# Local attention with q and k projected straight to head dims on partitions, rotary halves joined by SBUF DMAs, and a tanh gate

## The edit

Projection: one step now makes q alone or k alone for a group of two units (four heads). Its two matmuls per step have the weights stationary and the 512 tokens moving, so the result has head dims on partitions: one PSUM bank holds the first rotary halves of the four heads, the other the second halves. VectorE multiplies both banks by cos and by sin in two operations of 128x1024; GpSimd subtracts and adds, 128x512 each, and writes keys in the order that the scores want. SyncE then issues, for each group, sixteen DMAs of 32 partitions by 512 floats (64 KB) that place the halves in `qkT`. The turning of q and k on TensorE and the two copies out of it are gone. The steps run four units ahead of their use instead of two. q's scale is folded into the weights, which GpSimd rearranges during stage A.

Order: a unit's output product comes one iteration later, both halves of the turned probabilities are copied by ScalarE (before, one by VectorE), the values use PSUM bank 2, VectorE does the norms ahead of the rotary products. The eight `W2C` products move from the last head of stage A to the start of stage B.

End: the gate is a tanh with a halved reciprocal count, and one VectorE operation, in place of exp, an addition, a reciprocal and a product.

```diff
@@ -182,13 +180,14 @@
         o = 0
         xnT, o = part(early, o, [B, N])
         xlnT, o = part(early, o, [B, N])
-        wqk, o = part(early, o, [PAIRS, 2 * P])
+        wqk, o = part(early, o, [2, 2, PAIRS // 2, P])
         wv, o = part(early, o, [PAIRS, P])
         bo, o = part(early, o, [PAIRS, D])
         dead_in_b = o
         GA, o = part(early, o, [HA, D])
         wvT, o = part(early, o, [HA, D])
         after_b = o
+        wqk_in, o = part(early, o, [PAIRS, 2, 2, 2, DH // 2])
         assert o <= EARLY, o
         o = 0
...
         vS, o = part(stage, o, [2, BLK, P])
+        vB, o = part(stage, o, [2, BLK, P])
         assert o <= before_routed, o
         o = routed_weights
-        r1, o = part(stage, o, [2, 2 * BLK, 2, DH])
-        r2, o = part(stage, o, [2, 2 * BLK, 2, DH])
-        rot, o = part(stage, o, [2, BLK, 2 * P])
-        axB, o = part(stage, o, [N])
-        vB, o = part(stage, o, [2, BLK, P])
+        rc, o = part(stage, o, [2, 2, N])
+        rs, o = part(stage, o, [2, 2, N])
+        axB, o = part(stage, STAGE - 2 * N, [2, N])
+        rot, o = part(early, 0, [2, 2, N])
+        qkT, o = part(early, after_b, [2, 2, 2, N])
+        assert o <= EARLY, o
         nmB = sb("nmB", [P, 2, NW])
         rsB = sb("rsB", [P, 2, NW])
         riB = sb("riB", [P, NW])
-        assert o <= STAGE, o
         o = 0
@@ -435,7 +435,22 @@
             sp.dma_start(wvT, dram["WvT"]).then_inc(s_wv, 16)
             for t, name in ((cq, "cq"), (ck, "ck"), (cv, "cv"), (co, "co")):
                 sp.dma_start(t, dram[name]).then_inc(s_wc, 16)
-            sp.dma_start(wqk, dram["wqk"]).then_inc(s_wqk, 16)
+            sp.dma_start(wqk_in.rearrange("p a k h f d -> p a (k h f d)"), dram["wqk"]).then_inc(s_wqk, 16)
+            def place(j, qk, a):
+                sp.wait_ge(rot_in, 2 * (2 * j + qk + 1))
+                for f in range(2):
+                    for h in range(2):
+                        at, to = W * a + DH // 2 * h, DH * h + DH // 2 * f
+                        sp.dma_start(qkT[to:to + DH // 2, j % 2, qk, a, :],
+                                     rot[at:at + DH // 2, qk, f, :]).then_inc(qk_placed[qk][a], 16)
+            for j in range(NG):
+                if j >= 2:
+                    for h in range(2):
+                        sp.wait_ge(sim_out[h], 4 * (j - 1))
+                for qk, a in ((0, 0), (1, 0), (0, 1), (1, 1)) if j == 0 else ((0, 0), (0, 1), (1, 0), (1, 1)):
+                    place(j, qk, a)
             ov = out.rearrange("b (k p) d -> p (b k) d", p=P)
             for b in range(B):
@@ -486,21 +501,31 @@
                 pool.tensor_copy(gscr[:], GA[:, h, :]).then_inc(g_loaded, 1)
             head(0)
             head(1)
+            pool.wait_ge(s_wqk, 16)
+            for qk in range(2):
+                for f in range(2):
+                    to = wqk[:, qk, f].rearrange("p j (a h d) -> p (j a) h d", a=2, h=2)
+                    t = pool.tensor_scalar(to, wqk_in[:, :, qk, :, f, :], (SCALE, 1.0)[qk], None, ALU.mult)
+            t.then_inc(s_wq, 1)
             with pool.Fori(2, HA) as h:
                 head(h)
...
-                if u >= 2:
-                    pool.wait_ge(qkT_out, u - 1)
-                    pool.wait_ge(norm_in, 2 * (u - 1))
-                pool.tensor_tensor(rot[:, u % 2].rearrange("p a b -> p (a b)"),
-                                   r1[:, u % 2].rearrange("p a b c -> p (a b c)"),
-                                   r2[:, u % 2].rearrange("p a b c -> p (a b c)"), ALU.add).then_inc(rot_in, 1)
+            def add(s):
+                k, qk = s % 2, s % 2
+                pool.wait_ge(sT_in, 2 if s == 0 else B)
+                pool.wait_ge(roped, s + 1)
+                if s >= 2:
+                    for a in range(2):
+                        pool.wait_ge(qk_placed[qk][a], PLACED * (s // 2))
+                for f in range(2):
+                    to, a, b = rot[:, k, f, :], rc[:, k, f, :], rs[:, k, 1 - f, :]
+                    if qk == 1:
+                        to = to.rearrange("p (r i t) -> p i r t", r=2, t=W)
+                        a, b = (v.rearrange("p (i r t) -> p i r t", r=2, t=W) for v in (a, b))
+                    pool.tensor_tensor(to, a, b, (ALU.subtract, ALU.add)[f]).then_inc(rot_in, 1)
             def shifted(u):
@@ -523,19 +548,22 @@
                                                qcode[:, j, r:r + 1], None, ALU.is_equal)
                 t.then_inc(ohq_in, 1)
+            add(0)
+            pool.drain()
             pool.wait_ge(pv_done, B)
             pool.memset(vS[W:P, :, 0, :], 0.0).then_inc(vS_zero, 1)
             pool.drain()
-            add(0)
             add(1)
             shifted(0)
+            add(2)
+            add(3)
             for u in range(NU):
-                if u + 2 < NU:
-                    add(u + 2)
+                if u + 1 < NU:
+                    shifted(u + 1)
+                if u + 4 < NU:
+                    add(u + 4)
                 if u < B:
                     pick_columns(u)
-                if u + 1 < NU:
-                    shifted(u + 1)
@@ -700,14 +728,14 @@
                 pe.matmul(bank(b), identb[:], zerob[:], start=False, stop=True).then_inc(pv_done, 1)
-            def b_project(u):
-                b, p = divmod(u, PAIRS)
-                if u > 0:
-                    pe.wait_ge(roped, u)
-                to = ps[:, 0:2].rearrange("p k (a n) -> p (k a) n", a=2)
-                for k in range(BLK):
-                    t = pe.matmul(to[:, k, :], xlnT[:, b, k * P:(k + 1) * P], wqk[:, p, :],
-                                  start=True, stop=True)
+            def b_project(s):
+                j, qk = divmod(s, 2)
+                b, p = divmod(2 * j, PAIRS)
+                if s > 0:
+                    pe.wait_ge(roped, s)
+                for f in range(2):
+                    t = pe.matmul(bank(f), wqk[:, qk, f, p // 2, :], xlnT[:, b, :], start=True, stop=True)
                 t.then_inc(qk_out, 1)
...
-                    if jobs and not more:
-                        weights(jobs[0], prior=4 * h + b + 1)
-                        pe.wait_ge(s_wqk, 16)
+                    if not more:
+                        pe.wait_ge(s_wq, 1)
                         pe.wait_ge(sT_in, 2)
                         b_project(0)
@@ -752,38 +776,28 @@
                     if first and b == UNITS - 1:
                         weights(W_NULL, prior=4 * h + b + 2)
             sweep(pe, HA, head)
+            b_project(1)
             a_sums(HA - 1, UNITS - 1, 2)
             close(UNITS - 1)
-            pe.wait_ge(codes, 1)
-            for c in range(4):
-                n = min(P, CTX - c * P)
-                pe.transpose(ps[0:n, 4, c * KV_ROWS:(c + 1) * KV_ROWS], RE[0:KV_ROWS, c * P:c * P + n],
-                             ident[0:KV_ROWS, 0:KV_ROWS])
-            rows = slice(Q_AT, Q_AT + Q_ROWS)
-            pe.transpose(ps[:, 5, 0:Q_ROWS], qhalf[rows, :], ident[rows, rows]).then_inc(code_out, 1)
-            def b_turn(u):
-                pe.wait_ge(rot_in, u + 1)
+            def code_columns():
+                pe.wait_ge(codes, 1)
+                for c in range(4):
+                    n = min(P, CTX - c * P)
+                    pe.transpose(ps[0:n, 4, c * KV_ROWS:(c + 1) * KV_ROWS], RE[0:KV_ROWS, c * P:c * P + n],
+                                 ident[0:KV_ROWS, 0:KV_ROWS])
+                rows = slice(Q_AT, Q_AT + Q_ROWS)
+                pe.transpose(ps[:, 5, 0:Q_ROWS], qhalf[rows, :], ident[rows, rows]).then_inc(code_out, 1)
+            def b_values(u):
+                b, p = divmod(u, PAIRS)
+                if u == 0:
+                    pe.wait_ge(sT_in, UNITS - 1)
                 if u >= 2:
-                    pe.wait_ge(pT_in, u - 1)
-                    pe.wait_ge(pT_in_v, u - 1)
-                for i in range(2):
-                    for t4 in range(BLK):
-                        t = pe.transpose(ps[:, 2 + i, t4 * P:(t4 + 1) * P], rot[:, u % 2, t4, i * P:(i + 1) * P],
-                                         ident[:])
-                t.then_inc(qkT_out, 1)
-            def b_values(u):
-                b, p = divmod(u, PAIRS)
-                if u >= 1:
-                    pe.wait_ge(vB_in, u)
-                if u >= 2:
-                    pe.wait_ge(ax_in, u - 1)
+                    pe.wait_ge(pT_in, 2 * (u - 1))
                 for k in range(BLK):
-                    t = pe.matmul(ps[:, 6, k * P:(k + 1) * P], xlnT[:, b, k * P:(k + 1) * P],
+                    t = pe.matmul(ps[:, 2, k * P:(k + 1) * P], xlnT[:, b, k * P:(k + 1) * P],
                                   wv[:, p, :], start=True, stop=True)
                 t.then_inc(vB_out, 1)
@@ -793,9 +807,11 @@
                     pe.wait_ge(exp_in, 2 * u)
                 for h in range(2):
                     pe.matmul(bank(4 + h), identb[:], windowb[:], start=True, stop=True)
-                pe.wait_ge(qT_in, u + 1)
```

(208 more changed lines are left out.)

6 lines of the change are left out of this document (removed).

## The program it belongs to

```python
# x (4, 512, 128); heads 16, head width 64, window 64, everything float32
xn = layernorm(x)
# s: causal relu attention, 8 heads of width 128
sim = where(causal, relu((xn Wq)(xn Wk)^T), 0) / n;   s = xn + sum over heads of sim (xn Wv)
# f: local attention, plus routed attention of 7 windows x 2 groups
q, k, v = split((layernorm(xn) * ln_g + ln_b) @ w_qkv.T)   # 16 heads of 64
q = q * cos + rotate_half(q) * sin;  k = k * cos + rotate_half(k) * sin
sim = bq @ bk.T * 64 ** -0.5        # a window of 64 queries sees its own 64 keys and the 64 before
attn = softmax(where(allow, sim, -1e30));   local = (attn @ bv) @ w_lo.T
scores = coordinate descent of 20 steps -> top 32 queries and top 128 keys of each window and group
o = softmax attention of the chosen tokens with a null key; @ w_out, scattered back
f = (scattered + local) / (count + 1)
return x + s * (f * sigmoid(f))
```

## The kernel as it stood

| what | us |
|---|---|
| median of the runs | 847.32 |
| the profiled execution, its time | 842.83 |
| its span | 841.0 |
| PE busy in the span | 794.5 (94%) |
| DVE busy | 509.5 (61%) |
| ACT busy | 433.7 (52%) |
| POOL busy | 217.5 (26%) |
| PE busy in 350 to 400 us, middle of stage B | 49.69 of 50.00 |
| DVE, ACT, POOL busy in the same stretch | 39.62, 30.69, 21.33 |
| starts of two DMAs in SyncE's queue, one behind the other | 0.43 to 0.48 apart |
| landing of a 64 KB DMA (`causal`, `iota`) | 3.0, 2.5 |
| PE waits between 260 and 290 us, at L709, L795, L774, L808 | 1.5, 1.1, 0.4, 0.4 |

### Its profile

One profiled execution on the slowest core, in us unless ns is written; L12 is line 12 of the kernel. 1 busy time (PEld: TensorE's weight loads), 2 busy tenths in 40 slices (PEclk: granted clock), 3 DMA queues, 4 the chain that ended last, 5 costly groups with the idle time before them and its releaser, 6 DMA issues.

```text
span 841.0 us, 18438 instructions
## 1 busy us (share of the span) xinstructions
PE 794.5 (94%) x6593; PEld 652.9 (78%) x6629; DVE 509.5 (61%) x1128; ACT 433.7 (52%) x1573; POOL 217.5 (26%) x337
## 2 busy tenths in 40 slices
PE   3799999999998999999999999899999999999994
PEld 3588888878887787777877778778788788787873
DVE  6321334356635888878788787474565655556577
ACT  2242444432232665666656656375665656646561
POOL 1200000000001784343443434323312223223211
PEclk9999999999999999999999999999999999999997
DMA  8500000000000000000000000000000000000001
GB/s 239 247 1 1 1 0 0 0 0 0 1 1 1 2 2 2 2 2 2 2 2 2 3 2 2 1 1 1 0 0 0 1 1 1 2 0 0 0 12 39
DMA packets 10255, 12.10 MB, mean 14 GB/s; under 512 B 2128, under 2 KB 8784, under 8 KB 9552
## 3 DMA queue, kind: packets, MB, share of 16 engines
q1 hardware_dynamic: 10192, 11.24, 4.0%
HBM read 10.19 MB, written 1.05 MB: 13 GB/s over the span
## 4 chain that ended last, share of the span: by engine, by line
PE 87%; DVE 4%; ACT 3%; SPq 2%; issue 2%; POOL 1%; DVEq 1%; DMA 0%; POOLq 0%; ACTq 0%
PE ps L662 8%; PE ps L674 8%; PE ps L709 7%; PE ps L912 6%; PE ps L972 5%; PE ps L955 5%; PE ps L939 5%; PE ps L831 4%; PE ps L817 4%; PE ps L808 4%; PE ps L774 4%; PE ps L649 4%; PE ps L896 3%; PE ps L786 3%; PE ps L643 3%; PE ps L842 3%
## 5 line engine op out<-in xcount | busy, mean ns | idle before, releaser
L501 POOL TENSOR_TENSOR stage<-stage 128x1024 f32<-128x1024 f32 x32 | 75.5, 2358 | 124.7 <-DVE stage L1570 119.0
L1254 ACT ACTIVATE early<-ps,nmC 128x128 f32<-128x128 f32 (+1 forms) x224 | 77.8, 367 | 45.2 <-DVE dnC L1627 44.7
L1199 ACT ACTIVATE stage<-ps,nmB 128x128 f32<-128x128 f32 x256 | 89.7, 384 | 3.9 <-DVE nmB L1558 3.9
L662 PE MATMUL ps<-stage,early 128*128 128x128 f32 (+2 forms) x448 | 87.3, 323 | 0.0
L674 PE MATMUL ps<-stage 128*128 128x128 f32 (+2 forms) x448 | 85.9, 320 | 1.4 <-DVE stage L1445 1.4
L662 PEld LDWEIGHTS ps<-stage,early 128*128 128x128 f32 x448 | 65.1, 191 | 25.1 <-issue 15.0
L674 PEld LDWEIGHTS ps<-stage 128*128 128x128 f32 x448 | 65.1, 191 | 11.8 <-issue 1.6
L1440 DVE COPY stage<-ps 128x512 f32<-128x512 f32 x32 | 22.1, 691 | 85.2 <-PE ps L649 85.2
L550 POOL TENSOR_SCALAR stage<-iota,kvcol 128x128 f32<-128x128 f32 x112 | 66.4, 608 | 6.7 <-issue 6.7
L1622 DVE TENSOR_REDUCE nmC<-ps 128x4 f32<-128x512 f32 (+1 forms) x56 | 36.5, 652 | 51.8 <-PE ps L939 51.5
L955 PE MATMUL ps<-early,stage 128*128 128x512 f32 (+1 forms) x112 | 58.8, 606 | 3.7 <-ACT early L1266 3.7
(11 more groups left out here) (198 smaller groups left out, 1686.4 us busy)
## 6 DMA issues: line engine op xcount, KB each, us to landing
x<-in_x SPq DMA_DIRECT2D x4, 256.0 KB, 3.6
stage<-in_cq SPq DMA_DIRECT2D x1, 1024.0 KB, 6.1
stage<-in_ck SPq DMA_DIRECT2D x1, 1024.0 KB, 8.0
stage<-in_cv SPq DMA_DIRECT2D x1, 1024.0 KB, 10.1
stage<-in_co SPq DMA_DIRECT2D x1, 1024.0 KB, 13.3
early<-in_wqk SPq DMA_DIRECT2D x1, 1024.0 KB, 15.0
out<-stage SPq DMA_DIRECT2D x4, 256.0 KB, 2.3
stage<-in_Wq SPq DMA_DIRECT2D x1, 512.0 KB, 6.3
```

The costliest lines, as they stand in the source:

```text
L501: pool.tensor_tensor(rot[:, u % 2].rearrange("p a b -> p (a b)"), r1[:, u % 2].rearrange("p a b c -> p (a b c)"), r2[:, u % 2].rearrange(" ...
L662: t = pe.matmul(ps[:, 4 + s, at:at + q1 - q0], xnT[:, b, m * P:(m + 1) * P], yT[:, b % 2, q0:q1], start=True, stop=True)
L1199: t = act.activation(pB[:, u % 2, at, :], ps[:, 4 + h, i * P:(i + 1) * P], ACT.Exp, bias=nmB[:, u % 2, at:at + 1], accum_out=rsB[:, u % 2, ...
L1254: act.activation(pC[:, k, hg, 0:n], ps[:, 5 + k, hg * P:hg * P + n], ACT.Exp, bias=nmC[:, k, hg:hg + 1], accum_out=rsC[:, k, hg:hg + 1])
```

## Forecast, written ahead of the run

TensorE was taken to set the pace of the local attention. 21 us saved in the units, about +2 at the stage's end, -2 at its start and -4 at the kernel's end make -25 us: 821 us, range 809 to 835.

## Measured

Faster: a run takes 3.8% less time than it did.

| | before | after |
|---|---|---|
| median, us | 846.99 | 816.50 |
| lowest to highest | 841.55 to 850.73 | 813.10 to 820.92 |
| profiled execution: its time | 842.83 | 819.63 |
| its span | 841.0 | 817.8 |
| its mean granted clock | 0.993 | 0.984 |

The ratio estimated from these executions is 0.9622, with a 95% interval of 0.9569 to 0.9676. By the medians the kernel takes 30.5 us less. The kernel before has one execution more here than in the table at the top, which moves its median by 0.3 us.

The account below looks back on a forecast made before the run.

Parts of the forecast that it names:

- TensorE sets the pace of a unit, and the transposes are its work: Local attention: TensorE busy 49.69 of 50 us; without eight transposes (0.93 us) a unit costs it about 7.14 us, not 8.07.
- The projection costs the same: Local attention, TensorE: the projection streams the same number of columns as before.
- 0.15 us a unit given back: Local attention: the mix waits perhaps 0.15 us for ScalarE's two copies of the turned probabilities, 0.60 us each.
- 7.35 us for the unit with a margin for VectorE: Local attention: 7.35 us a unit, 0.7 us saved in some 29 units, 21 us; up to 4 more if VectorE keeps up.
- VectorE's round of 6.9 to 7.3 us comes close: Local attention: two rotary products, a maximum, exponentials, a norm and hand-overs make 6.9 to 7.3 us a unit.
- About +2 us in the last units of the stage: Last two units before the stage's end: they lose a projection but not their softmax chain, about +2 us.
- About -2 us at the start of the stage: Stage start: the moved products and two further projections fill waits, about -2 us.
- -4 us for the gate: Kernel end: a 3.35 us reciprocal and the addition before it leave the last chain, -4 us; earlier sequences' are hidden.
- The transfers have slack: DMAs: sixteen issues at 0.47 us are 7.5 us for two units, which take 14.7; landing took 2.5 to 3.0 us.
- the forecast's worst case: Transfers don't overlap: 19.2 us a group against 16.1, 50 us lost, about 893 us; slower by over 1% given 0.06.

## Review

### Why the prediction was right

Faster by 25 us was forecast, with 821 us as the time (847.3 less 25 is 822); the median is 816.5 us. The main cause of the gain is TensorE's work in the local attention, of which eight transposes a unit are gone. With eight transposes a unit put back on TensorE and all else of the change kept, the kernel took 838.1 us where the changed one took 813.2 us at like granted clock (0.990 to 0.992): 24.8 of the 29.4 us between the kernels before and after.

- **TensorE sets the pace of a unit, and the transposes are its work.** Right. A unit fell from 8.07 to 7.24 us, TensorE is busy 49.63 of 50 us in the middle of the stage, and with the transposes back a unit is 8.07 us again. A ScalarE copy of 0.60 us and a VectorE copy of 0.68 us followed each turning of q and k, and both are gone too. The Trainium skill, page "TensorE: Matmul & The Clock Gate", section "Part 4: PE-mode transpose", says that a transpose's output goes to PSUM and needs a copy after it; the trace agrees.
- **The projection costs the same.** Right: a unit's share streams four matmuls of 256 columns before and two of 512 after, and TensorE's busy time on all projections was 60.9 us before and 60.5 us after.
- **0.15 us a unit given back, since the mix waits for ScalarE's two copies of the turned probabilities, and 7.35 us for the unit with a margin for VectorE.** Right in kind, too careful in size: the mix waits about 0.1 us, and VectorE's round costs nothing as it has 0.33 us of room. 7.24 instead of 7.35 is 3 us over the 26 full units, the larger part of what the forecast missed.
- **VectorE's round of 6.9 to 7.3 us comes close.** Right, and shown: the round is 6.91 us, and two more VectorE operations, which held it for 1.96 us together, made a unit 8.91 us long. It would be the limit had the unit shrunk by another 0.33 us.
- **About +2 us in the last units of the stage, which lose a projection but not their softmax chain.** Right: two units without a projection take 6.20 us each, where a full unit less the projection's slot of 1.93 us would be 5.31, so about 1.8 us are lost in both. TensorE waits 0.73 us in each of them for ScalarE's exponentials.
- **About -2 us at the start of the stage, by moved products and two further projections that fill waits.** Right in kind, too careful in size. Counted from the same instruction of stage A, from which on both ran at full clock, the first window mask comes 1.3 us earlier than before, though two more projections (3.8 us) now stand ahead of it, and 0.4 us of waits are left. With six of the eight value-output products back in the stage before, the waits are 1.66 us and by the same count the first mask comes 3.4 us later than in the changed kernel.
- **-4 us for the gate.** Right: the path from the last mean to the last addition went from 7.27 to 3.60 us, and with the gate alone changed the kernel took 839.4 us where the one before took 842.5, at clocks of 0.994 and 0.993. The reciprocals of the three earlier sequences were hidden but for at most 1.5 us: from the first routed scores to the last mean it is 288.4 us before and 286.9 us with the gate alone.
- **The transfers have slack.** Right: each 64 KB transfer landed 2.0 us after its issue at the median (at most 3.8), and the forecast's worst case, 1.2 us for each of sixteen one behind the other, a price that it took from no measurement, did not come about. The issues were slower than the 0.47 us taken, 0.59 us at the median, which is 9.4 us of SyncE in the 14.5 us of two units. At the very start of the stage there was no slack: GpSimd waited once 5.4 us until its first halves had been moved.

One cost was not forecast. Between the last window mask and the first routed scores the kernel after takes 28.1 us and the one before 22.9. VectorE does the norms of a unit ahead of the copies of the picked queries there, and TensorE waits 1.56 us for the last copy:

```profile
502.80 4.64 PE L950 MATMUL ps<-NK,early 128*128 128x16 f32 x32 [1.56 <-DVE early L1592]
```

From about 504.5 to 511 us its clock was at 0.5 of full speed in this execution. Half of that stretch, about 3.4 us, is the clock's by this estimate, and 1.8 us are left for the wait and the order. The wait isn't needed for the clock to fall: with the gate alone changed, in the order of the kernel before, it fell to 0.5 in the same stretch too, which then took 24.6 us. This cost offsets part of what the units and the start gained beyond the forecast, so the total came nearer than its terms did.

### What to carry to other kernels

Where one engine is 99% busy in a stage, a unit's work taken off it comes back nearly whole, up to the round of the next engine: add up that round, operation by operation, including the waits inside it, before counting on more. An engine that is 56% busy over the kernel, and 73% in the stage, can be 0.3 us from being the limit, since its idle time lies inside its own round. Price an added operation by what runs beside it: two VectorE operations held their engine for 1.38 us in some units and for 1.96 us where they met GpSimd's copies. A slow operation on the last chain is worth its length once, however many times it is executed.

### What the runs showed of the hardware

- TensorE's granted clock fell from its upper level (2.4 GHz) to half of it (1.2 GHz) in some executions of the same code and not in others. In every kernel's stage A TensorE issues matmuls of 16 columns from 70 to 72 us on, with a wait of 0.8 us ahead of them. In the profiled executions of the kernel before and of the one with six products moved back, the clock stayed at 1.00 there. In those of the changed kernel, of the one with transposes back, of the one with VectorE work and of the one with the gate alone, it fell, to a mean of 0.65 to 0.75 from 68 to 78 us. With the gate alone, whose work up to there is that of the kernel before, the first window mask came at 276.6 us and not at 269.05, and in both it came 183.4 us after the same instruction of stage A (at 85.70 us before, at 93.28 us with the gate alone). Executions of the kernel before ranged from 842.45 us at a clock of 0.993 to 852.95 us at 0.980. What tips it was not found.
- DMAs at 31% of the sixteen engines, 75 GB/s from SBUF to SBUF, did not slow VectorE: the rotary product of 128x1024 took 1.22 us before and 1.22 us beside them, and the norms' product of 128x512 on SBUF 0.69 us at the median in both kernels. By the Trainium skill, page "Trainium Architecture — The Big Picture", section "What this means for kernel authors", engine lanes and DMA ports of SBUF can't contend; the trace agrees.
- VectorE and GpSimd took longer where they worked on SBUF side by side; no run here changes that alone. The added VectorE operation of 128x512 took 0.69 us in the four units where it ran beside none of GpSimd's copies, and 1.12 and 0.84 us beside them, while a copy of 0.51 us took 0.79. In the changed kernel the longest of the norms' products took 1.77 us in place of 0.69, beside GpSimd's addition of the rotary products, while VectorE's rotary product, which reads PSUM, took its 1.22 us beside the copies too. A drain ahead of an operation cost little: 0.77 us from one start to the next.
